# Cross-attention heads in halves of 512 tokens, and cross-attention loops in turns of two pairs of chunks

## The chip, the cores and the metric

The kernel runs on one core of one Trainium2 chip. The metric is the device time of one execution in microseconds, the median of several runs. The engines have queues of their own: TensorE (PE in the profile, its weight loads PEld), VectorE (DVE), ScalarE (ACT), GpSimd (POOL) and SyncE (SP), which issues the transfers.

## The reference, cut to what matters

The reference is a two-layer network on `x` of 16 batches x 64 tokens x 256 (1,024 tokens). Six blocks follow each other: cross-attention with relative positions, latent attention, mixture of experts, masked cross-attention, delta-rule attention with an MLP, and an MLP in blockwise FP4. The change touches the two cross-attentions. Each has 16 heads of 16 dimensions and 1,601 context rows per batch:

```python
q = layernorm(x) @ Wq + bq            # all 1,024 tokens
k, v = ctx @ Wk + bk, ctx @ Wv + bv   # 16 x 1,601 rows
# first: scores also get q . rel_k[clip(j - i, -2, 2)], and the output softmax . rel_v[...]
# second: context rows that mask_BxS2 marks are left out
x = x + softmax((q k^T + ...) / 4) v @ Wo + bo
```

## The kernel before

Both blocks are built by `cross_attention`, the first with `rel`, the second with `mask`. A loop written out in Python goes over the 16 batches; every engine has a `body` for a batch, and their order is kept by semaphores. While batch b is attended, the keys and row maxima of batch b + 1 are made.

The 1,601 context rows are 13 chunks of 128 (`NCH`), taken in pairs c, c + 1: seven "pairs", the last of one chunk. On TensorE a pair has three parts. `scores(c)` writes four banks (1 to 4), a bias of the row maxima first (L934) and then the products of queries and keys (L942); ScalarE reads all four with the exponential (L583, L585) into a slot of `PT`. `project_values(c)` makes the values of a pair (L903) in bank 0; VectorE copies them to a slot of `V` (L729, L733). `attend_values(a)` multiplies the weights of one chunk with the values (L922). `scores` of the next pair waits until ScalarE has read the banks.

The maxima of the next batch come from bf16 keys `kbf`. For each of the four key blocks (about 400 rows, `NKB` = 4) and each of four half groups of heads `maximum(u)` writes two banks, 5 and 6 (L878; for key block 0 of the first attention four table products more, L883), and VectorE reduces them (L702). `maximum(u)` waits until the reduction of u - 1 is through (`max_read`). Some maxima are taken ahead in `headed` (L855, L696); the rest, `LOOPED`, are twelve in the first attention and ten in the second, and the tables `SCORED`, `VALUED` and `PROJECTED` place them between the parts of the loop. Behind the loop `key_block(..., 0)` (L792) makes the first key block of the batch after next. It writes banks 5 and 6 and waits for all maxima:

```python
follows = next_keys(b)
if follows:
    pe.wait_ge(max_read, units(b + 2))
    key_block(*follows, 0)
attend_values(NCH - 1)
```

The loop on TensorE, per pair: scores, a maximum, the attention of the pair before, in one case another maximum, the projection of the next pair, a maximum.

At the head of a stage the layer norm goes over all eight tiles of 128 tokens on VectorE (L90 to L100), with one square root on ScalarE; TensorE makes the keys of batch 0, then transposes all tiles (`ln_tensor`, L178), then makes all queries in four steps of 512 columns (L824). Then `body(-1)` takes the 16 maxima of batch 0, alternating with half key blocks of batch 1. In the first attention their first four need `Dxb`, which GpSimd makes from the queries (L481). Behind them VectorE adds the output bias to the whole of X (L766), then makes the masked queries of batch 1 (L660 to L667). In the second attention the tiles of X are first completed with the picked expert rows (L616), two additions a tile.

## Time and profile before

| what | value |
|---|---|
| median of 3 runs | 2634.69 us (2631.03 to 2641.21) |
| profiled execution, its own time | 2644.9 us |
| its span | 2643.1 us |
| busy: PE, PEld | 2439.4 us (92%), 1761.7 us (67%) |
| busy: DVE, ACT, POOL | 1402.9 us (53%), 986.3 us (37%), 512.5 us (19%) |
| mean granted TensorE clock | 0.962 of full speed |

A time in the rows below is counted from the span's start. "Granted clock" is the share of TensorE's full clock that was granted: 1.00 is 2.4 GHz, 0.50 is 1.2 GHz. The starts of PE's groups are sound, their ends are modelled; so prices on TensorE are read from start to start.

### The profile page before, as it was taken

To read this page: it belongs to the slowest core of one execution; us is meant where nothing else is said; L and a number is where in the kernel's file an instruction comes from. 1 tells how busy PE (TensorE), PEld (TensorE's weight loads), DVE (VectorE), ACT (ScalarE), POOL (GpSimd) and SP (SyncE) were. 2 spreads that over 40 slices of the span, in tenths; PEclk is the share of its full clock that TensorE was granted. 3 is DMA by queue.
4 is the path that set the end of the run, shared out by engine and by line. 5 is a ranking of instruction groups with operands and counts; after the bars stand their busy time and mean duration, and the time that the engine had idled before them with its cause. 6 is when DMAs were issued, how large, how long until landed. Compare 5 with 4: busy or idle time off the path is not lost. (4 is left out here: it accounts for less than half of the span.)

```text
span 2643.1 us, 90979 instructions
## 1 busy us (share of the span) xinstructions
PE 2439.4 (92%) x41473; PEld 1761.7 (67%) x41473; DVE 1402.9 (53%) x2296; ACT 986.3 (37%) x1350; POOL 512.5 (19%) x488
## 2 busy tenths in 40 slices
PE   7999999999998888979999999999788899897898
PEld 3677776776777655647676767677567677776466
DVE  4454554455453562365545554554556666665568
ACT  2333333333332331234444444443433344333223
POOL 2322323323321212311111111110011111111000
PEclk8999999999998789989999999999899999999899
DMA  2111111111111322301111111120100000000200
GB/s 95 27 41 39 29 44 33 33 40 33 33 34 67 125 97 72 96 28 46 33 46 33 46 33 46 33 54 27 55 3 3 3 3 3 4 3 3 84 1 16
DMA packets 56727, 102.18 MB, mean 39 GB/s; under 512 B 10400, under 2 KB 49024, under 8 KB 55024
## 3 DMA queue, kind: packets, MB, share of 16 engines
q1 hardware_dynamic: 54448, 91.25, 11.3%
q8 instruction: 331, 5.42, 0.9%
q0 software_dynamic: 1904, 5.15, 0.5%
q14 instruction: 44, 0.36, 0.0%
HBM read 90.20 MB, written 9.21 MB: 38 GB/s over the span
## 5 line engine op out<-in xcount | busy, mean ns | idle before, releaser
L702 DVE TENSOR_REDUCE x_mx<-banks 128x2 f32<-128x800 f32 (+1 forms) x362 | 357.1, 990 | 420.0 <-PE banks L878 293.3
L903 PE MATMUL banks<-x_wv,x_cT 128*128 128x256 f32 (+1 forms) x1664 | 422.5, 396 | 4.6 <-DVE x_nmb L714 4.6
L792 PE MATMUL banks<-x_cT,x_wk 128*128 128x400 f32 (+1 forms) x1024 | 384.7, 518 | 8.0 <-DMA x_cT<-in_ctx 5.7
L903 PEld LDWEIGHTS banks<-x_wv,x_cT 128*128 128x128 f32 (+1 forms) x1664 | 296.6, 188 | 67.7 <-DVE x_nmb L714 5.8
L583 ACT ACTIVATE x_PT<-banks 128x2048 f32<-128x2048 f32 (+1 forms) x112 | 196.7, 1756 | 339.2 <-PE banks L942 339.2
L585 ACT ACTIVATE x_PT<-banks,x_kbs 128x1024 f32<-128x1024 f32 (+1 forms) x208 | 221.3, 1111 | 232.8 <-PE banks L942 232.8
L792 PEld LDWEIGHTS banks<-x_cT,x_wk 128*128 128x128 f32 x1024 | 189.1, 193 | 139.7 <-issue 26.5
L942 PE MATMUL banks<-x_qbd,x_kT 32*128 32x128 f32 x6656 | 247.6, 273 | 0.0
L942 PEld LDWEIGHTS banks<-x_qbd,x_kT 32*128 32x128 f32 x6656 | 244.0, 185 | 3.5
L922 PE MATMUL banks<-x_PT,x_V 128*32 128x64 f32 (+1 forms) x13312 | 234.5, 221 | 1.6 <-ACT x_PT L585 0.8
L922 PEld LDWEIGHTS banks<-x_PT,x_V 128*32 128x32 f32 (+1 forms) x13312 | 197.2, 110 | 49.8 <-issue 43.0
L450 POOL TENSOR_TENSOR x_kbf<-x_kT,x_mb 128x400 bf16<-128x400 f32 (+1 forms) x128 | 122.2, 958 | 557.1 <-ACT x_kT L513 557.0
L696 DVE TENSOR_REDUCE x_mx<-banks 128x4 f32<-128x1600 f32 (+1 forms) x75 | 136.7, 1823 | 79.0 <-PE banks L855 79.0
L733 DVE COPY x_V<-banks 128x512 f32<-128x512 f32 (+1 forms) x208 | 133.4, 642 | 84.4 <-PE banks L903 84.4
L517 ACT ACTIVATE x_kT<-banks,x_bk 128x65 f32<-128x65 f32 (+2 forms) x192 | 87.4, 492 | 153.4 <-PE banks L792 153.4
L455 POOL CAST x_kbf<-x_kT 128x800 bf16<-128x800 f32 (+2 forms) x80 | 56.9, 723 | 404.2 <-ACT x_kT L517 386.5
L2391 PE MATMUL banks<-d_KQ,d_KB 64*64 64x64 f32 x3584 | 125.3, 220 | 9.8 <-issue 4.7
L2391 PEld LDWEIGHTS banks<-d_KQ,d_KB 64*64 64x64 f32 x3584 | 113.1, 134 | 27.1 <-issue 26.8
L513 ACT ACTIVATE x_kT<-banks,x_kshift 128x400 f32<-128x400 f32 (+1 forms) x128 | 76.1, 595 | 144.9 <-PE banks L792 144.9
L878 PE MATMUL banks<-x_kbf,x_qbf 32*128 32x400 bf16 (+1 forms) x724 | 123.2, 340 | 6.4 <-POOL x_Dxb L481 3.0
L2067 ACT ACTIVATE d_Y<-banks 128x512 f32<-128x512 f32 x96 | 57.4, 598 | 184.2 <-PE banks L2391 184.0
L934 PE MATMUL banks<-x_nmb,x_ones 32*128 32x512 bf16 (+2 forms) x896 | 104.2, 370 | 6.1 <-ACT x_PT L585 2.1
(411 smaller groups left out, 3631.6 us busy)
## 6 DMA issues: line engine op xcount, KB each, us to landing
x_cT<-in_ctx SPq DMA_DIRECT2D x96, 400.0 KB, 3.7
x_cT<-in_ctx SPq DMA_DIRECT2D x32, 401.0 KB, 3.9
e_up<-in_mo_up SPq DMA_DIRECT2D x9, 512.0 KB, 15.9
e_down<-in_mo_down SPq DMA_DIRECT2D x9, 512.0 KB, 15.8
x_mrow<-in_mask_row SPq DMA_DIRECT2D x1, 3202.0 KB, 14.2
t_w<-in_db_w SPq DMA_DIRECT2D x3, 1024.0 KB, 6.9
e_rows<-in_c_unfilled SPq DMA_DIRECT2D x1, 2967.0 KB, 13.6
e_xg<-e_rows SPq DMA_DIRECT2D x23, 129.0 KB, 2.1
```

Source lines behind the costliest of these rows:

```text
L450: pool.tensor_tensor(kbf[:, gg, at], kT[:, 1 - p, gg, at], mb[:, 1 - p, at], ALU.mult).then_inc(kbf_done, 1)
L583: act.activation(out, got, ACT.Exp, scale=HD ** -0.5, bias=0.0).then_inc(exp_done, n2)
L585: act.activation(out[:, :, a], got[:, :, a], ACT.Exp, scale=HD ** -0.5, bias=kbs[0:CHK[c], p, c + a:c + a + 1]).then_inc(exp_done, 1)
L696: dve.reduce_max(mx[:, gg::2, kb], g.PS[:, 1:1 + RT, 0:KBS[kb]], AXX).then_inc(head_read, 1)
L702: dve.reduce_max(mx[:, H0[k]:H0[k] + 3:2, kb], g.PS[:, first:first + 2, 0:KBS[kb]], AXX).then_inc(max_read, 1)
L733: dve.tensor_copy(V[0:VCH[c], c % 6:c % 6 + n2, :, 0:HD], PJ[pb][0:VCH[c], 0:D * n2].rearrange("p (a h d) -> p a h d", a=n2, h=H)).then_in ...
L792: last = pe.matmul(PJ[pb][:, 0:KBS[k]], wk[:, c, gg, :], cT[:, (p + 1) % 2, c, KB0[k]:KB0[k] + KBS[k]], start=c == 0, stop=c == KC - 1)
L878: last = pe.matmul(g.P[first + x][:, 0:KBS[kb]], qbf[rows(r), gg, :, :].rearrange("p i q -> p (i q)"), kbf[rows(r), gg, keys], start=True, ...
L903: last = pe.matmul(PJ[pb][0:VCH[c + k], D * k:D * k + D], cT[:, p, cc, VK0[c + k]:VK0[c + k] + VCH[c + k]], wv[:, cc, :], start=cc == 0, s ...
L922: last = pe.matmul(OT[r:r + 32, S * (h // 4):S * (h // 4) + S], V[0:VCH[c], c % 6, h, :], PT[0:VCH[c], c // 2 % NPT, c % 2, S * h:S * h + ...
L942: last = pe.matmul(SC[r][0:SCH[c + a], at:at + HPT * S], kT[rows(r), p, gg, 128 * (c + a):128 * (c + a) + SCH[c + a]], qbd[rows(r), p, gg, ...
L2391: last = pe.matmul(out, lhs(E[e], hp), rhs(E[e], hp), start=k > 0 or start, stop=True, skip_group_check=True)
```

## The change

Three things change in both attentions.

The loop goes in turns of two pairs. In a turn TensorE takes a maximum, the scores of a pair, the projections of the next two pairs directly behind each other, a maximum, the scores of the second pair, a maximum, and then the attention of the second pair of the turn before and the first pair of this one, four chunks in a row. For that the odd pairs are projected into bank 5 and not bank 0, so they wait for the maximum read there, and the next maximum waits for the copy of the values. `V` gets eight slots (six before) and `PT` three in both attentions (two before in the second). In the first attention the twelfth looped maximum, `LAST`, stands between the loop and the key block.

The head goes in halves of 512 tokens: layer norm, transposes and queries of the first four tiles, then the first maxima, and the transposes and queries of the second half between these maxima. The maxima of batch 0 of the first attention begin with key block 1 (`FIRST`).

The addition of the bias to X moves from behind the maxima of batch 0 to behind the first values copy of batch 0.

```diff
+def ln_half_vector(dve, g, n, m, h, ready=None):
+
+    s = g.sems
+    tiles = range(NT // 2 * h, NT // 2 * h + NT // 2)
+    at = slice(tiles[0], tiles[-1] + 1)
+    moments, root, scaled = (s["ve"], s["sd"], s["rs"]) if h else (s["half_ve"], s["half_sd"], s["half_rs"])
+    done = (n if h else m) + 1
+    for t in tiles:
+        if ready is not None:
+            dve.wait_ge(*ready(t))
+        dve.bn_stats(g.stats[:, t, :], g.X[:, t, :]).then_inc(s["bn"], 1)
+    for t in tiles:
+        dve.wait_ge(s["bn"], 2 * NT * n + NT * h + NT // 2)
+        dve.bn_aggr(g.mv[:, t, :], g.stats[:, t, :]).then_inc(s["bn"], 1)
+    dve.wait_ge(s["bn"], 2 * NT * n + NT * h + NT)
+    dve.tensor_scalar(g.rs[:, at], g.mv[:, at, 1], 1e-5, None, ALU.add).then_inc(moments, 1)
+    dve.wait_ge(root, done)
+    dve.reciprocal(g.rs[:, at], g.sd[:, at]).then_inc(scaled, 1)
+    dve.wait_ge(scaled, done)
+    for t in tiles:
+        dve.tensor_scalar(g.XN[:, t, :], g.X[:, t, :], g.mv[:, t, 0:1], g.rs[:, t:t + 1],
+                          ALU.subtract, ALU.mult).then_inc(s["xn"], 1)
+
+
+def ln_half_root(act, g, n, m, h):
+    s = g.sems
+    at = slice(NT // 2 * h, NT // 2 * h + NT // 2)
+    moments, root = (s["ve"], s["sd"]) if h else (s["half_ve"], s["half_sd"])
+    act.wait_ge(moments, (n if h else m) + 1)
+    act.activation(g.sd[:, at], g.rs[:, at], ACT.Sqrt).then_inc(root, 1)
+
+
...
+        V = sb("V", [128, 8, H, 32])
+        NPT = 3
...
-                self.V = [bank.use(0) for _ in range(0, NCH, 2)] if attend else None
+                self.V = [bank.use(k % 2) for k in range(NPAIR)] if attend else None
                 self.WO = tail and not p
 
...
@@ -349,15 +380,12 @@
         NHD = len(HEADED)
         KP = 2 if mask else 1
         ALL = [(kb, k) for kb in range(NKB) for k in range(4)]
+        FIRST = ALL[4:] + ALL[:4] if rel else ALL
         LOOPED = [(kb, k) for kb, k in ALL if (kb, k % 2) not in HEADED]
-        if mask:
-            SCORED = {2: 1, 4: 3, 6: 5, 8: 7, 10: 9}
-            PROJECTED = {0: 0, 2: 2, 4: 4, 6: 6, 8: 8}
-            VALUED = {}
-        else:
-            SCORED = {2: 1, 4: 3, 6: 6, 8: 8, 10: 10}
-            VALUED = {4: 4}
-            PROJECTED = {0: 0, 2: 2, 4: 5, 6: 7, 8: 9, 10: 11}
+        FRONT = {0: 0, 1: 1, 2: 3, 3: 4, 4: 6, 5: 7, 6: 9}
+        BACK = {1: 2, 3: 5, 5: 8} if mask else {1: 2, 3: 5, 5: 8, 6: 10}
+        LAST = () if mask else (11,)
...
+                    if rel and not attend:
+                        keys(bank, plan, p, 0, (NKB - 1,))
                     if attend:
...
-            keys(Bank(SECT[0][2]), SECT[0][1][0], 1, 0)
+            keys(Bank(SECT[0][2]), SECT[0][1][0], 1, 0, range(NKB - 1 if rel else NKB))
...
+                act.wait_ge(q_full, u + 1)
+                act.activation(qT[:, gg, 512 * t:512 * t + 512], g.P[pb][:, :], ACT.Identity,
+                               bias=bq[:, gg:gg + 1]).then_inc(q_out, 1)
+
             for k in range(NKB):
-                if k == rooted:
-                    ln_root(act, g, n)
+                if k == (NKB - 2 if mask else 0):
+                    ln_half_root(act, g, n, m, 0)
                 if k == 0:
                     act.wait_ge(wk_in, 32)
+                    if not mask:
+                        ln_half_root(act, g, n, m, 1)
+                if k == NKB - 1:
+                    ln_copies(act, g, n, (0, 1))
+                if k == NKB - 1 and rel:
+                    act.wait_ge(w_in, 16 * NLOAD)
+                    query(0, 0)
+                    query(1, 1)
                 key_block(Bank(SECT[0][2]), SECT[0][1][0], 1, k, 0)
-            ln_copies(act, g, n)
-            act.wait_ge(w_in, 16 * NLOAD)
-            for u in range(4):
-                t, gg = divmod(u, 2)
-                act.wait_ge(q_full, u + 1)
-                act.activation(qT[:, gg, 512 * t:512 * t + 512], g.P[u][:, :], ACT.Identity,
-                               bias=bq[:, gg:gg + 1]).then_inc(q_out, 1)
+            if mask:
+                act.wait_ge(w_in, 16 * NLOAD)
+                query(0, 0)
+                query(1, 1)
+                ln_half_root(act, g, n, m, 1)
+
+            def second_half(k, gg):
+                if (k, gg) in ((0, 1), (1, 0)):
+                    ln_copies(act, g, n, (2 + k,), 0)
+                if (k, gg) in ((1, 1), (2, 0)):
+                    query(1 + k, 0)
...
                 if ahead:
                     for k in range(0 if b == 0 else 1, NKB) if attend else ():
-                        key_block(bank, plan, p, k, b + 1)
+                        key_block(bank, plan, p, k, b + 1, None if b else second_half)
+                        if b == 0:
+                            second_half(k, 1)
...
+            if mask:
+                add_picks(range(0, NT // 2))
+            ln_half_vector(dve, g, n, m, 0, (lambda t: (pick_done, 2 * t + 2)) if mask else None)
+            if mask:
+                add_picks(range(NT // 2, NT))
+            else:
+                ln_half_vector(dve, g, n, m, 1)
...
+            if mask:
+                ln_half_vector(dve, g, n, m, 1, lambda t: (pick_done, 2 * t + 2))
...
-                    if later(b) or c >= 6:
-                        dve.wait_ge(av_done, NCH * b + (c - 4 if c >= 6 else 0))
+                    if later(b) or c >= 8:
+                        dve.wait_ge(av_done, NCH * b + (c - 6 if c >= 8 else 0))
...
+                if attend and ahead:
+                    maximum(FRONT[0])
                 if attend:
                     values(0)
+                if b == 0:
+                    dve.wait_ge(bias_out, 1)
+                    dve.wait_ge(g.sems["xn"], NT * (n + 1))
+                    dve.tensor_tensor(g.X[:, :, :], g.X[:, :, :], bo[:, None, :].to_broadcast([128, NT, D]), ALU.add)\
+                       .then_inc(bias_out, 1)
                 if b == B - 1:
                     dve.wait_ge(wo_read, B // 2 - 1)
                     ln_most_moments(dve, g, n + 1, m)
-                for c in range(0, NCH, 2) if attend else ():
-                    if ahead and c in SCORED:
-                        maximum(SCORED[c])
-                    if ahead and c in VALUED:
-                        maximum(VALUED[c])
-                    if ahead and c in PROJECTED:
-                        maximum(PROJECTED[c])
-                    if c + 2 < NCH:
-                        values(c + 2)
+                for k in range(0, NPAIR, 2) if attend else ():
+                    if k and ahead:
+                        maximum(FRONT[k])
+                    for j in (k + 1, k + 2):
+                        if j < NPAIR:
+                            values(2 * j)
+                        if j == k + 1 and j in FRONT and ahead:
+                            maximum(FRONT[j])
+                    scored = min(k + 1, NPAIR - 1)
+                    if ahead and scored in BACK:
+                        maximum(BACK[scored])
+                for u in LAST if attend and ahead else ():
+                    maximum(u)
...
-                        dve.wait_ge(bias_out, 1)
-                        dve.wait_ge(g.sems["xn"], NT * (n + 1))
-                        dve.tensor_tensor(g.X[:, :, :], g.X[:, :, :], bo[:, None, :].to_broadcast([128, NT, D]), ALU.add)\
-                           .then_inc(bias_out, 1)
...
-            for k in range(NKB):
+            for k in range(NKB - 2):
...
-            ln_tensor(pe, g, n)
-            pe.wait_ge(w_in, 16 * NLOAD)
-            xnt_ready(pe, g, n)
-            for u in range(4):
+
+            def query(u, pb):
                 t, gg = divmod(u, 2)
                 for c in range(KC):
-                    last = pe.matmul(g.P[u][:, :], wq[:, c, gg, :], g.XNT[:, c, 512 * t:512 * t + 512],
+                    last = pe.matmul(g.P[pb][:, :], wq[:, c, gg, :], g.XNT[:, c, 512 * t:512 * t + 512],
                                      start=c == 0, stop=c == KC - 1)
                 last.then_inc(q_full, 1)
+
+            if mask:
+                key_block(Bank(SECT[0][2]), SECT[0][1][0], -1, 1, NKB - 2)
+            ln_tensor(pe, g, n, pairs=(0, 1))
+            key_block(Bank(SECT[0][2]), SECT[0][1][0], -1, 1, NKB - 1 if mask else NKB - 2)
+            pe.wait_ge(w_in, 16 * NLOAD)
+            pe.wait_ge(g.sems["xnt"], NT // 2 * n + 2)
+            query(0, 0)
+            query(1, 1)
+            if rel:
+                key_block(Bank(SECT[0][2]), SECT[0][1][0], -1, 1, NKB - 1)
+
+            def second_half(u):
+                if u == 3:
+                    ln_tensor(pe, g, n, pairs=(2,), bank=0)
+                if u == 5:
+                    pe.wait_ge(g.sems["xnt"], NT // 2 * n + 3)
+                    ln_tensor(pe, g, n, pairs=(3,), bank=0)
+                if u == 7:
+                    xnt_ready(pe, g, n)
+                    query(2, 0)
+                if u == 9:
+                    pe.wait_ge(q_out, 3)
+                    query(3, 0)
...
-                        if rel:
-                            pe.wait_ge(dxb_done, 2 * (b + 2))
                         for pb, use in plan.K[NKB - 1] if attend else ():
                             pe.wait_ge(free[pb], bank.value(pb, use))
-                    if u == 0 or order[u - 1][0] < kb:
+                    if u == 0 or order[u - 1][0] != kb:
+                        if rel and kb == 0:
+                            pe.wait_ge(dxb_done, 2 * (b + 2))
                         pe.wait_ge(kbf_done, cast(b + 1, kb))
...
                 def project_values(c):
                     pb = take(bank, plan.V[c // 2])
+                    if pb and ahead:
+                        pe.wait_ge(max_read, units(b + 1) + FRONT[c // 2])
...
+                if b == 0:
+                    pe.wait_ge(q_out, 4)
...
-                    for c in range(0, NCH, 2):
-                        scores(c)
-                        if ahead and c in SCORED:
-                            maximum(SCORED[c])
-                        for a in (c - 2, c - 1) if c else ():
-                            attend_values(a)
-                        if ahead and c in VALUED:
-                            maximum(VALUED[c])
-                        if c + 2 < NCH:
-                            project_values(c + 2)
-                        if ahead and c in PROJECTED:
-                            maximum(PROJECTED[c])
+                    for k in range(0, NPAIR, 2):
+                        if ahead:
+                            maximum(FRONT[k])
+                        scores(2 * k)
+                        for j in (k + 1, k + 2):
+                            if j < NPAIR:
+                                project_values(2 * j)
+                        if k + 1 < NPAIR:
+                            if ahead:
+                                pb, use = plan.V[k + 1]
+                                pe.wait_ge(free[pb], bank.value(pb, use))
+                                maximum(FRONT[k + 1])
+                            scores(2 * k + 2)
+                        scored = min(k + 1, NPAIR - 1)
+                        if ahead and scored in BACK:
+                            maximum(BACK[scored])
+                        for j in (k - 1, k):
+                            for a in (2 * j, 2 * j + 1) if 0 <= j < NPAIR - 1 else ():
+                                attend_values(a)
+                    for u in LAST if ahead else ():
+                        maximum(u)
...
+                        if rel and u == 3:
+                            pe.wait_ge(ds_done, 1)
+                        second_half(u)
```

## Rows read from the trace of the kernel before

**Rows 1.** Windows: stretch, length, busy us by engine, granted clock, DMA share, GB/s.

```profile
256.00:800.00 544.00, 537.77 (x9274) 385.90 (x9272) 271.14 (x337) 199.24 (x219) 160.46 (x130) 1.00 0.13 34
...
40.00:48.00 8.00, 8.00 (x28) 3.31 (x28) 3.64 (x4) 1.09 (x4) 1.26 (x3) 0.50 0.01 2
```

**Rows 2.** Costliest groups on the page: line, tiles, count; busy, mean ns; idle, releaser.

```profile
L702 DVE TENSOR_REDUCE x_mx<-banks 128x2 f32<-128x800 f32 (+1 forms) x362 | 357.1, 990 | 420.0 <-PE banks L878 293.3
```

**Rows 3.** Timeline of TensorE, a batch of the first attention: start, duration, instructions.

```profile
124.05 0.40 PE L934 MATMUL banks<-x_nmb,x_ones 32*128 32x512 bf16 x4 [0.15 <-DVE x_mx L696]
...
127.46 1.99 PE L903 MATMUL banks<-x_wv,x_cT 128*128 128x256 f32 x8
...
129.39 0.34 PE L878 MATMUL banks<-x_kbf,x_qbf 32*128 32x401 bf16 x2
...
131.05 0.34 PE L878 MATMUL banks<-x_kbf,x_qbf 32*128 32x401 bf16 x2
...
131.55 1.10 PE L922 MATMUL banks<-x_PT,x_V 65*32 65x64 f32 x64
...
149.54 0.34 PE L878 MATMUL banks<-x_kbf,x_qbf 32*128 32x400 bf16 x2
...
150.97 0.34 PE L878 MATMUL banks<-x_kbf,x_qbf 32*128 32x400 bf16 x2
...
151.25 1.10 PE L922 MATMUL banks<-x_PT,x_V 128*32 128x64 f32 x64
...
152.28 1.13 PE L903 MATMUL banks<-x_wv,x_cT 128*128 128x256 f32 x4
...
153.34 0.34 PE L878 MATMUL banks<-x_kbf,x_qbf 32*128 32x400 bf16 x2
...
155.20 2.96 PE L792 MATMUL banks<-x_cT,x_wk 128*128 128x401 f32 x8
```

**Rows 4.** Timeline of TensorE, a batch of the masked attention.

```profile
1263.95 1.89 PE L895 MATMUL banks<-x_wo,x_oN 128*128 128x256 f32 x8
...
1265.68 1.89 PE L903 MATMUL banks<-x_wv,x_cT 128*128 128x256 f32 x8
...
1267.50 0.39 PE L934 MATMUL banks<-x_nmb,x_ones 32*128 32x512 bf16 x4
...
1268.72 1.99 PE L903 MATMUL banks<-x_wv,x_cT 128*128 128x256 f32 x8
...
1271.12 0.39 PE L934 MATMUL banks<-x_nmb,x_ones 32*128 32x512 bf16 x4
...
1293.19 0.30 PE L934 MATMUL banks<-x_nmb,x_ones 32*65 32x256 bf16 x4
...
1294.89 2.96 PE L792 MATMUL banks<-x_cT,x_wk 128*128 128x401 f32 x8
```

**Rows 5.** Timeline of TensorE, start of the first attention.

```profile
23.32 1.91 PE L178 MATMUL banks<-ident,XN 128*128 128x128 f32 x16
...
26.21 7.11 PE L824 MATMUL banks<-XNT,x_wq 128*128 128x512 f32 x16 [0.98 <-ACT XNT L162]
...
38.97 0.52 PE L878 MATMUL banks<-x_kbf,x_qbf 32*128 32x401 bf16 x2 [3.03 <-POOL x_Dxb L481]
...
40.41 3.02 PE L792 MATMUL banks<-x_cT,x_wk 128*128 128x401 f32 x4
```

**Rows 6.** Timeline of VectorE, starts of both attentions.

```profile
8.68 2.71 DVE L90 BATCH_NORM_STATS2 ln_stats<-X 128x6 f32<-128x256 f32 x8 [8.68 <-DMA ident<-in_c_ident]
...
12.78 3.10 DVE L100 TENSOR_SCALAR XN<-X,ln_mv,ln_rs 128x256 f32<-128x256 f32 x8
...
61.18 2.29 DVE L766 TENSOR_TENSOR X<-X,x_bo 128x2048 f32<-128x2048 f32 x1
...
1142.78 0.17 DVE L660 COPY x_kbs<-x_kbias 128x13 f32<-128x13 f32 x1 [8.40 <-ACT x_qT L552]
...
1164.20 2.92 DVE L766 TENSOR_TENSOR X<-X,x_bo 128x2048 f32<-128x2048 f32 x1
```

More of the change, by code:

```diff
@@ L77, in __init__ @@
         self.sems = {}
-        for n in ("x_in", "bn", "ve", "sd", "rs", "xn", "tr", "xnt", "most_ve", "most_sd", "most_rs", "y_moments"):
+        for n in ("x_in", "bn", "ve", "sd", "rs", "xn", "tr", "xnt", "most_ve", "most_sd", "most_rs", "half_ve", "half_sd", "half_rs",
+                  "y_moments"):
             self.sems[n] = ctx.enter_context(nc.semaphore("ln_" + n))
@@ L155, in ln_root, with ln_copies @@
     act.activation(g.sd[:, :], g.rs[:, :], ACT.Sqrt).then_inc(s["sd"], 1)
-def ln_copies(act, g, n):
+def ln_copies(act, g, n, pairs=range(NT // 2), bank=None):
     s = g.sems
-    for k in range(NT // 2):
+    for k in pairs:
         act.wait_ge(s["tr"], NT // 2 * n + k + 1)
         act.activation(g.XNT[:, :, 256 * k:256 * k + 256],
-                       g.P[k][:, :].rearrange("p (c n) -> p c n", c=KC), ACT.Copy).then_inc(s["xnt"], 1)
+                       g.P[k if bank is None else bank][:, :].rearrange("p (c n) -> p c n", c=KC), ACT.Copy).then_inc(s["xnt"], 1)
 def ln_scalar(act, g, n):
@@ L168, in ln_scalar, with ln_tensor @@
     ln_copies(act, g, n)
-def ln_tensor(pe, g, n, xn=None):
+def ln_tensor(pe, g, n, xn=None, pairs=range(NT // 2), bank=None):
     s = g.sems
     xn = g.XN if xn is None else xn
-    for k in range(NT // 2):
+    for k in pairs:
         pe.wait_ge(s["xn"], NT * n + 2 * k + 2)
@@ L177, in ln_tensor @@
             for t in (2 * k, 2 * k + 1):
-                last = pe.transpose(g.P[k][:, 256 * c + 128 * (t % 2):256 * c + 128 * (t % 2) + 128],
+                last = pe.transpose(g.P[k if bank is None else bank][:, 256 * c + 128 * (t % 2):256 * c + 128 * (t % 2) + 128],
                                     xn[:, t, 128 * c:128 * c + 128], g.ident[:, :])
@@ L507, in _, with key_block @@
         def _(act):
-            def key_block(bank, plan, p, k, b):
+            def key_block(bank, plan, p, k, b, behind=None):
                 for gg in range(2):
+                    if behind and gg:
+                        behind(k, 0)
                     pb, use = plan.K[k][gg]
@@ L610, in _, with add_picks @@
                 dve.wait_ge(g.sems["x_in"], 32)
-            for t in range(NT) if mask else ():
-                dve.wait_ge(pick_in[t], 16)
-                for k in (0, 1):
-                    if k:
-                        dve.wait_ge(pick_done, 2 * t + 1)
-                    dve.scalar_tensor_tensor(g.X[:, t, :], picks[:, t, k, :], mk.moved.weight[:, k, t:t + 1], g.X[:, t, :],
-                                             ALU.mult, ALU.add).then_inc(pick_done, 1)
-            ln_vector(dve, g, n, ready=(lambda t: (pick_done, 2 * t + 2)) if mask else None)
+            def add_picks(tiles):
+                for t in tiles:
+                    dve.wait_ge(pick_in[t], 16)
+                    for k in (0, 1):
+                        if k:
+                            dve.wait_ge(pick_done, 2 * t + 1)
+                        dve.scalar_tensor_tensor(g.X[:, t, :], picks[:, t, k, :], mk.moved.weight[:, k, t:t + 1], g.X[:, t, :],
+                                                 ALU.mult, ALU.add).then_inc(pick_done, 1)
+            if mask:
[5 more added lines that the diff above has]
+                ln_half_vector(dve, g, n, m, 1)
             dve.wait_ge(w_in, 16 * NLOAD)
@@ L859, in maximum @@
                 def maximum(u):
-                    order = LOOPED if attend else ALL
+                    order = LOOPED if attend else FIRST
                     kb, k = order[u]
@@ L921, in attend_values @@
                         r = 32 * (h % 4)
-                        last = pe.matmul(OT[r:r + 32, S * (h // 4):S * (h // 4) + S], V[0:VCH[c], c % 6, h, :],
+                        last = pe.matmul(OT[r:r + 32, S * (h // 4):S * (h // 4) + S], V[0:VCH[c], c % 8, h, :],
                                          PT[0:VCH[c], c // 2 % NPT, c % 2, S * h:S * h + S], start=c == 0 and h < 4,
```

15 lines of the change are left out of this document (6 added, 9 removed).

## Prediction

> **What bounds the kernel now.** I read the windows first, to see which engine fills the two cross-attentions (R, the first, with relative positions; M, the later masked one), then the timeline of TensorE through one batch of each, then the start of each stage on TensorE and VectorE. The reader is to see four things. In the steady batches TensorE is busy for 537.77 of 544 us at a granted clock of 1.00 [rows 1]. So a batch costs what TensorE's queue takes from start to start, waits included. I write S for the scores of a pair of chunks, P for the projection of its values, X for one "maximum" of a half head-group, A for "attend_values" of a pair, K for the key block at the end. An X followed by an X is no matter of TensorE: the second starts 1.43 us after the first [rows 3], because both use the same two banks and VectorE has to read the first in between, 990 ns a time [rows 2], with a hand-over on each side. Third, the score banks give a floor: in M the second S starts 3.62 us after the first [rows 4], since its four banks are read out by ScalarE in between. Fourth, the stage starts hold waits of their own [rows 5, 6].
>
> **The loops.** The change removes no arithmetic; it regroups it. Prices, start to start: S with its table products to P 3.41, P to X 1.93, X with table products to X 1.66 and such an X to A 0.50, X to X 1.43, X to A 0.28, A to P 1.03, half a P to X 1.06 [rows 3]. S to P without an X is 1.22 [rows 4]. What does not occur before is P behind P. The nearest row: eight passes of the same size stood between neighbours of the same tile shape for 1.73 us (the output product ahead of P), against 1.93 with a change of shape on both sides [rows 3, 4]. So a double P is 1.93 + 1.73 = 3.66; its bounds are 3.46 (no edge at all) and 3.86 (nothing saved). A double A lies between 2.06 and 1.86 by the same 0.20; I take 1.97. X to P in the shared bank is new too: P now has to wait until VectorE has read the X ahead of it, so it is the X to X wait, 1.43, or at most the 1.66 of the slower kind; I take 1.45.
>
> [...]
>
> R, one batch from the end of its first P to K, after: X 0.50, S 3.41, PP 3.66, X to X 1.66, then X 0.50 and A 1.03 but not before the read, so 1.66, X 0.50, S to P 1.22, PP 3.66, X to X 1.43, X to A 0.28, AA 1.97, X to P 1.45, one and a half P 1.73 + 1.06 = 2.79, X to X 1.43, 0.28, AA 1.97. Then the tail, where there is no projection left to lie between the maxima: X, the short S and X 1.43 (bound by the read), X and A 1.31 but not before the read, so 1.43, and the last X, which the change puts directly ahead of K. K writes the banks that X used and waits for all maxima, so another 1.45 of which only some 0.3 is work. Before, a short S and an A lay over that read. Sum 32.18. Before: 155.20 - 124.05 = 31.15, plus the 0.15 of idle in front [rows 3], 31.30. So **+0.88 us a batch**, in the 14 batches that have a K behind them: **+12.3 us**. What stands behind the waiting K on TensorE is only the last A and the small products of the next batch; VectorE, ScalarE and GpSimd get their next input later by the same amount and nothing of theirs becomes the bound.
>
> M, same way: X to P 1.45, PP 3.66. The first turn has a single A, so the next S is bound by ScalarE: floor 3.62, with an X in front 3.72 (estimate: some 0.1 of the X is not hidden). S to P 1.22, PP 3.66, X to X, A, AA 3.68 and X to P 1.45, together 5.13, one and a half P 2.79, then 3.72 to the short S (the X, X, AA path gives 3.68, ScalarE's floor 3.72), short S to K 1.70 [rows 4]. Sum 27.05, against 1294.89 - 1267.50 = 27.39 [rows 4]. **-0.34 us a batch**, 15 batches: **-5.1 us**. M has ten looped maxima, not twelve, and none just ahead of K, which is the whole difference to R.
>
> Bounds of the loops: if PP, AA and X to P all go to their upper ends, each batch gets 0.6 + 0.2 + 0.4 = 1.2 longer, if all to their lower ends about 0.9 shorter. I take half of either for the range, since they need not go together: some 13 us up or down over 29 batches.
>
> A third V slot pair and a third PT slot in M cost nothing: they only take waits away from copies that had none on the path. No DMA is added or moved past another on any queue.
>
> **The heads.** The second half of the transposes (four 128-token pairs took 1.91 us) and of the queries (7.11 us for four) moves from ahead of the first X into the loop of the first maxima [rows 5]. That is 0.96 + 3.55 = 4.5 us of TensorE work that moves and stays: in that loop TensorE, not VectorE, is the limit. So the gain is in waits alone.
>
> R: the first X no longer waits 3.03 us for GpSimd's tables, since key block 1 comes first [rows 5]. The add of 2.29 us on X leaves VectorE's chain to the first batch [rows 6] and goes behind the first values copy, where the 3.41 us S covers it; without that cover it would cost its 2.29. TensorE's clock: from 40 to 48 us it was granted 0.50, the 1.2 GHz level, after that wait [rows 1], and a half key block took 3.02 us [rows 5] where half of a K at full clock is under 1.5 (a whole one: 2.96 [rows 3]). Two such halves and the maxima between them give back about 3.7 if the wait is gone and the clock stays up. Against it: ScalarE now takes both square roots before the first key copies. The second root needs half the normalisation (3.10 / 2) and half the moments (2.71 / 2) [rows 6] behind the first, so key copies start about 2.6 us later and TensorE's second key block with them. And ScalarE copies the transposes behind key block 2, so TensorE waits for its first query about 1.0 longer than now (0.98 [rows 5]). Sum: -3.0 - 2.3 - 3.7 + 2.6 + 1.0 = **-5.4 us**, between -9 (the second root hidden) and -1 (a clock drop in the longer wait before the queries).
>
> M: VectorE sat 8.40 us until queries were out [rows 6]; now it works through, with one more root trip and half-size steps, about 1.5. So -6.9. Against it: the moved 4.5 us of TensorE work lie partly beside that wait today and then lie wholly in the loop, which costs between 0 and 4.5; I take 1.2, nearer to 0, because most of the queries are still running when VectorE is free again. The add of 2.92 [rows 6] leaves the chain, of which about 0.5 comes back, since M's first S is short: -2.4. While VectorE works through the second half TensorE runs out of work, as in R before the change, and the clock may fall; half of R's 3.7: +1.9. Sum **-6.2**, between -8 and -2.
>
> **Total** on the profiled execution (2643.1 span, 2644.9 its own time, 10.2 above the median): 12.3 - 5.1 - 5.4 - 6.2 = -4.4, thus 2640.5 there and **2630.3** against the median of 2634.69. A difference of 0.5%, 13 us, is about what a measurement of this kernel tells from none.
>
> **The rivals.** [...] Chance 0.2, most of it at the half-way end. [...]
> (b) The clock falls in R's tail: from the short S to K TensorE works only about 2.4 of 4.3 us. If it drops to 1.2 GHz in a batch, the K behind it (2.9 us) takes twice as long. Slower by 0.5% once the drop comes in (13 + 4.4) / 2.9 = 6 of the 14 batches; in all 14, +41, 2671. For it: the low clock in 40 to 48 us, behind an idle of 3.03 [rows 1, 5]; against it: no gap in the tail is longer than 1.2 us. 0.1.
> (c) Grouping saves nothing and X to P costs the slow 1.66: +1.2 a batch, 29 batches, +35 - 4, 2666; half of it 2648. 0.12. [...]
> (d) The heads bring nothing, since the waits only move: 2642. 0.08.
> (e) The forecast, 2621 to 2642. 0.5.
>
> **Numbers.** (a) lies mostly under 2621.5, as does a little of (e)'s edge: faster by over 0.5% 0.2. (b) and most of (c): slower 0.2. The rest 0.6. The range leaves out the far half of (a) and of (b) and (c): 2613 to 2651.
>
> **What would show it.** R's batch about 0.9 us longer, with TensorE idle 1.2 us directly before K on VectorE's last maximum; M's about 0.3 shorter, with some 0.9 us before its third S on ScalarE. PP at 3.6 to 3.7. First X of R near 35 (38.97 - 3.0 - 4.5 + 2.6 + 1.0); in M the copy at 1142.78 some 7 us earlier and the first X close behind. No add on X between the last maximum and the first batch's mask. The forecast is wrong if PP or AA come far off, if the granted clock in the loops leaves 1.00, or if the first X does not come earlier.

## The result, and the profile after

| | us |
|---|---|
| before, median of 4 runs | 2634.28 (2631.03 to 2641.21) |
| after, median of 4 runs | 2677.37 (2667.08 to 2681.29) |
| ratio | 1.0133, 95% interval 1.0105 to 1.0161 |
| profiled execution after, its span | 2680.7, 2678.9 (before 2644.9, 2643.1) |

Slower by 1.3%, where no change was forecast and the range ended at 2651. I went through the trace by the start of ScalarE's copy of a batch's result, which stands once in each batch. The heads gained: R's first batch ends 5.4 us earlier; from the first picked rows to the end of M's first batch it takes 90.3 us instead of 97.1. The loops lost: 13 batches of R take 673.2 us instead of 637.9, 14 batches of M 629.4 instead of 612.9. The stretches that the change doesn't touch differ by +4.7 us (between R and M) and -8.2 us (behind M) in the two profiles.

The windows that answer to [rows 1], and three short ones:

```profile
256.00:800.00 544.00, 517.24 (x8569) 373.96 (x8568) 259.69 (x317) 189.03 (x214) 156.25 (x129) 0.98 0.12 34
40.00:48.00 8.00, 8.00 (x34) 3.79 (x33) 5.13 (x6) 3.61 (x8) 0.97 (x3) 1.00 0.01 2
298.00:300.00 2.00, 2.00 (x6) 1.65 (x5) 0.00 (x0) 1.43 (x1) 0.00 (x0) 0.50 0.43 92
360.00:362.00 2.00, 2.00 (x4) 1.01 (x4) 0.36 (x2) 0.00 (x0) 0.00 (x0) 0.50 0.03 8
716.00:724.00 8.00, 6.91 (x45) 3.20 (x41) 1.81 (x4) 0.97 (x4) 0.00 (x0) 0.50 0.12 42
```

In R's loop TensorE is now busy 517 of 544 us, and at some places its granted clock is 0.50. In the head (40 to 48 us) the clock stays up, as forecast. The traces give the clock as a share and not in GHz. In this trace bf16 passes of 128 columns (L1454) mostly start 56 ns apart at 1.00 and 107 ns at 0.50, so 2.3 and 1.2 columns a ns (an estimate; 2.4 and 1.2 GHz agree with it if a column takes one cycle); the float32 passes of a P (256 columns, L996) start 216 and 427 ns apart. What TensorE waited for in the loops (total us, times, longest), first R (106 to 780 us), then M (1238 to 1868 us):

```profile
PE banks L861 <- DVE x_mx L764: 14.2, 13, 1.1
PE banks L1035 <- issue: 11.0, 8, 2.4
PE banks L969 <- DVE x_mx L764: 5.4, 10, 0.5
PE banks L969 <- issue: 1.1, 1, 1.1
PE banks L1015 <- issue: 0.6, 2, 0.3
```

```profile
PE banks L1035 <- issue: 6.6, 5, 2.3
PE banks L1027 <- ACT x_PT L636: 5.3, 14, 0.4
PE banks L1015 <- issue: 4.8, 9, 1.0
PE banks L1027 <- issue: 1.7, 2, 1.1
PE banks L969 <- issue: 1.0, 1, 1.0
PE banks L996 <- issue: 0.7, 1, 0.7
```

The waits for VectorE ahead of the key block (1.09 us, 13 times) and for ScalarE were forecast. "Issue" was not: TensorE stands still and waits for nothing that the profile shows. In the loops before there is one such idle, of 0.2 us. The batch that answers to [rows 3]:

```profile
122.38 3.72 PE L996 MATMUL banks<-x_wv,x_cT 128*128 128x256 f32 x16
126.03 0.34 PE L969 MATMUL banks<-x_kbf,x_qbf 32*128 32x401 bf16 x2
...
136.46 1.99 PE L1015 MATMUL banks<-x_PT,x_V 128*32 128x64 f32 x128
138.39 0.34 PE L969 MATMUL banks<-x_kbf,x_qbf 32*128 32x400 bf16 x2
138.40 0.55 PE L1027 MATMUL banks<-x_nmb,x_ones 32*128 32x512 bf16 x4
138.62 0.99 PE L1035 MATMUL banks<-x_qbd,x_kT 32*128 32x128 f32 x23
141.78 0.59 PE L1035 MATMUL banks<-x_qbd,x_kT 32*128 32x128 f32 x9 [2.16 <-issue]
...
151.69 0.34 PE L969 MATMUL banks<-x_kbf,x_qbf 32*128 32x400 bf16 x2
153.12 2.96 PE L861 MATMUL banks<-x_cT,x_wk 128*128 128x401 f32 x8 [1.09 <-DVE x_mx L764]
```

The prices are the forecast's: double P 3.65 us (3.66), double A 1.93 (1.97), last maximum to keys 1.43 (1.45). But the scores at 138.62 stop after 23 of 32 passes, in the middle of a group with no wait in it, and go on 2.16 us later. They stop at other passes in other batches, or not at all, so batches of one kind take between 49.15 and 53.53 us.

**Where they stop.** I counted TensorE's instructions up to each idle, as they stand in the trace in the order of their starts. After, there are 85,069: 41,473 weight loads and as many products (one of each is a pass), 1,903 semaphore instructions and 220 others of its sequencer. The trace has two passes for each float32 product of the program (the 64 products of a double A are the x128 at 136.46) and one for each bf16 product (the two of a maximum are the x2 at 138.39). Some of the idles ("shifted" is the kernel of experiment 5), with the count's remainder on division by 256:

```
kernel   start us  idle us  batch  instructions before  mod 256
after R    141.78     2.16      0                 3010      194
after R    296.61     2.30      3                 8129      193
after R    761.24     2.40     12                23490      194
after M   1358.71     1.45     18                36801      193
after M   1775.76     0.84     27                51650      194
shifted R  158.52     1.41      0                 3521      193
shifted R  357.87     2.54      4                 9923      195
```

All 11 idles of R and all 18 of M have a remainder of 193 to 195, and so have all 169 "issue" idles in the loops of the eleven traces of this case. So in these loops TensorE stops at the edges of blocks of 256 instructions. The profile's queue of instructions (packets, MB, share), before and after, fits:

```profile
q8 instruction: 331, 5.42, 0.9%
q8 instruction: 332, 5.44, 0.8%
```

Each of these packets has 16,384 bytes, that is 64 for each of 256 instructions, and the count (84,902 instructions before, 85,069 after) gives 331 and 332 blocks, one for each packet. In the loops before, only one edge shows an idle (0.25 us at 450.11 us, remainder 193).

**Theory 1:** blocks arrive at a limited rate, and the regrouped loop uses one up faster. A double A alone is 256 instructions in 1.93 us, with a maximum and scores close behind. From edge to edge I counted 2.5 to 2.8 us at such places (106 to 310 us); before, where an A stood between projections, 3.4 at the shortest and mostly 5 to 6 (112 to 260 us). **Rivals:** the heads lose (A); the idles come without regard to the grouping (B); context loads in the way of the instruction packets are the whole cause (C), or transfers have nothing to do with it (D); they belong to certain batches or places (E); it needs the double P or the maxima's waits (F).

### The profile page after: what moved, and what is told of

Its sections match the earlier page's. It is cut to its first block and busy times, and to the rows that moved or that the text cites. A ratio compares the mean times of both kernels' runs of the same rounds, so it can differ in the third digit from the quotient of the medians.

```text
span 2678.9 us, 91134 instructions
## 1 busy us (share of the span) xinstructions
PE 2428.5 (91%) x41473; PEld 1775.7 (66%) x41473; DVE 1414.4 (53%) x2300; ACT 984.3 (37%) x1352; POOL 511.5 (19%) x488
## 5 line engine op out<-in xcount | busy, mean ns | idle before, releaser
L996 PE MATMUL banks<-x_wv,x_cT 128*128 128x256 f32 (+1 forms) x1664 | 401.5, 393 | 7.8 <-DVE x_nmb L776 4.3
L996 PEld LDWEIGHTS banks<-x_wv,x_cT 128*128 128x128 f32 (+1 forms) x1664 | 308.0, 190 | 72.2 <-issue 12.8
L1035 PE MATMUL banks<-x_qbd,x_kT 32*128 32x128 f32 x6656 | 254.5, 273 | 18.5 <-issue 18.5
L1015 PE MATMUL banks<-x_PT,x_V 128*32 128x64 f32 (+1 forms) x13312 | 225.5, 221 | 9.8 <-issue 9.4
## 6 DMA issues: line engine op xcount, KB each, us to landing
e_rows<-in_c_unfilled SPq DMA_DIRECT2D x1, 2967.0 KB, 14.5
```

Source lines behind the costliest of these rows:

```text
L996: last = pe.matmul(PJ[pb][0:VCH[c + k], D * k:D * k + D], cT[:, p, cc, VK0[c + k]:VK0[c + k] + VCH[c + k]], wv[:, cc, :], start=cc == 0, s ...
L1015: last = pe.matmul(OT[r:r + 32, S * (h // 4):S * (h // 4) + S], V[0:VCH[c], c % 8, h, :], PT[0:VCH[c], c // 2 % NPT, c % 2, S * h:S * h + ...
L1035: last = pe.matmul(SC[r][0:SCH[c + a], at:at + HPT * S], kT[rows(r), p, gg, 128 * (c + a):128 * (c + a) + SCH[c + a]], qbd[rows(r), p, gg, ...
```

## The experiments

**1. The heads alone** (loops, tables and buffers of before).

```diff
-                    for k in range(0, NPAIR, 2):
-                        if ahead:
-                            maximum(FRONT[k])
-                        scores(2 * k)
+                    for c in range(0, NCH, 2):
+                        scores(c)
+                        if ahead and c in SCORED:
+                            maximum(SCORED[c])
...
```

> The heads of the change with the loops of the kernel before. Theory 1 (TensorE's instructions arrive in blocks of 256, and the changed loops use up a block in 2.5 us where the loops before took about 5, so the loss is in the loops alone): TensorE idles on 'issue' for under 1 us in both loops, as before, and only the heads count: R's first batch ends 5.4 us earlier as in the changed kernel, M's head gives 2 to 6 more, in all 2622 to 2627 us. Rival A (the loss comes with the heads, by their half-size steps and their place in VectorE's and ScalarE's queues): 2640 or more. Rival B (nothing of the loss is settled by where the groups stand): irregular 'issue' idles of over 10 us in the loops here too.

Measured: 2632.05 us against 2644.64 of the kernel before on the same chip, ratio 0.9942 (0.9925 to 0.9959). The kernel before takes some 10 us more here than on the chip of the result, so here and below the ratio counts. "Issue" is 0.2 us in each loop, and the batches are those of before (48.27 and 49.83 us in R). The loss isn't the heads': A falls, and B.

**2. The loops alone** (the other half of the diff, on the heads of before).

> The regrouped loops with the heads of the kernel before. Theory 1 (blocks of 256 instructions used up too fast in the regrouped loops): all of the loss and none of the gain, 2675 to 2695 us, with 10 us or more of 'issue' idle on TensorE in each loop, each at the edge of a block. Rival A (the heads lose): within 15 us of the kernel before, 2630 to 2650.

Measured: ratio 1.0198 (1.0182 to 1.0214), 2698.72 us. "Issue" is 14.8 us in R and 14.5 in M. Loss and gain add up: 1.98% - 0.58% = 1.40%, against 1.33% for both.

**3. The two A of a turn parted.**

```diff
                         for j in (k + 1, k + 2):
                             if j < NPAIR:
                                 project_values(2 * j)
+                            if j == k + 1 < NPAIR and k:
+                                for a in (2 * k - 2, 2 * k - 1):
+                                    attend_values(a)
...
-                        for j in (k - 1, k):
+                        for j in (k,) if k + 1 < NPAIR else (k - 1, k):
```

> The changed kernel with the two attend_values of a turn parted: the earlier pair stands between the turn's two projections, the later one where it was. The projections no longer stand back to back. Theory 1: no 256 instructions in a row take less than some 4 us any more, so the 'issue' idles go from 13 and 15 us to under 3 in each loop; each batch pays 0.6 us for the parted projections, and M's scores wait for ScalarE by up to 0.9 us in two places a batch (floor 3.62 us). R then 10 to 20 us shorter than in the changed kernel, M between 15 shorter and 10 longer; in all 2640 to 2675. Rival C (the idles come from transfers that are in the way, whatever the order): 'issue' idles of 10 us or more in each loop as in the changed kernel.

Measured: 2681.54 us, ratio 1.0138 (1.0123 to 1.0153). All that TensorE waited for in R and in M:

```profile
PE banks L861 <- DVE x_mx L764: 14.2, 13, 1.1
PE banks L1027 <- ACT x_PT L634: 6.4, 26, 0.3
...
PE banks L1027 <- ACT x_PT L636: 16.9, 39, 0.6
PE banks L969 <- DVE x_mx L764: 2.8, 13, 0.2
```

No "issue" idle is left, and batches of one kind are equal to 0.02 us (R 50.46 and 52.24, M 44.87 and 46.61) but for two in R where the clock fell and one in M. That is theory 1's. But the time didn't fall: this order pays 2.2 to 2.4 us a batch in R and 1.9 in M, against before. Of that 0.5 us in R and 1.2 in M are scores that wait for ScalarE; the price of the parted projections wasn't measured by itself. R's 13 batches are 3.1 us shorter than in the changed kernel, where I expected 10 to 20.

**4. Short context loads** (`KBS[k]` tokens become 8 in the destination and the source of the load in the loop).

> The changed kernel in which the context loads inside both loops bring 8 tokens of each key block instead of 400 (the rest of the tile keeps the context of the first batches, so all later batches compute with stale keys and values). Queues, waits and instructions stay. Theory 1 in its narrow form (a block used up in 2.5 us is too fast, by itself): 'issue' idles stay at the same edges but get shorter, at most 1 us each, since a block's packet is no longer behind a load; some 3 to 8 us per loop are left. Rival C (the loads in the way of the instruction blocks are the whole cause): no 'issue' idle over 0.2 us is left, and the time falls by 20 us or more. Rival D (the idles have nothing to do with transfers): idles and time as in the changed kernel, 2670 to 2682.

Measured in one run: 2672.04 us (before, on the same chip, 2644.64). The changed kernel's own runs spread from 2667 to 2681, so this time decides nothing. "Issue" in R's loop:

```profile
PE banks L1035 <- issue: 6.5, 8, 1.2
...
PE banks L969 <- issue: 1.2, 1, 1.2
PE banks L1015 <- issue: 1.1, 3, 0.4
```

The idles stay at the same instructions (all 11 of R and 16 of 18 in M). In R 8.8 us are left of 12.8, the longest 1.24 us instead of 2.40; in M 13.4 of 14.9, the longest 1.59 instead of 2.31. I expected 3 to 8 us in each loop and none over 1 us, so the loads do less than I thought, and C falls. D falls by the instruction packets, whose transfers are in the trace: at seven edges of the changed kernel's loops the next packet starts only 1.96 to 2.70 us after the edge, behind 360 to 410 KB of context loads; with short loads it starts 0.74 to 1.56 us after the same edges. So the loads stretch some of the idles and hardly cause any: with short loads two of the 29 are gone and three are new.

**5. The stream shifted by 128 instructions**, once.

```diff
+                for j in range(32 if rel else 0):
+                    pe.matmul(OT[:, 0:8], bvx[:, j % 4, :], wo[:, j % 4, 0:8], start=True, stop=True)
                 for j in range(4):
```

> The changed kernel with 32 small products (128 TensorE instructions with their weight loads) added once, ahead of R's first batch; their results are overwritten. Everything behind them stands 128 instructions later in TensorE's stream. Theory 1: all 'issue' idles still fall on the edges of blocks of 256, so they are found 128 instructions away from where they were, in other batches and other places of a batch (in the changed kernel 141.78, 241.35, 251.51, 296.61 us, half a batch position each), about as many and as long as before: 8 to 18 us in each loop, R's batches again of very different lengths but not the same ones. Rival E (the idles belong to certain batches or places of the loop, by what the other engines or transfers do there): the same batches are long as in the changed kernel.

Measured in one run: 2685.36 us (before, on the same chip, 2634.87). The nine idles of R's loop have remainders of 193 to 195 again (table above), so they moved in the program: batch 3, with 2.30 us in the changed kernel, has none; batch 4, with none, has 2.54. E falls. They sum to 10.3 us in R and 17.0 in M, so the shift doesn't rid the loops of them.

**6. Small products by themselves**, ahead of R's first batch.

```diff
+                for j in range(512 if rel else 0):
+                    pe.matmul(OT[32 * (j % 4):32 * (j % 4) + 32, 0:64], bvx[:, j % 4, 0:32], wo[:, j % 4, 0:64],
+                              start=True, stop=True, skip_group_check=True)
```

> The kernel with the heads alone, and 512 more products of the shape of attend_values (1,024 passes, with their weight loads 2,048 instructions, eight blocks of 256) in one run ahead of R's first batch; their results are overwritten. It measures by itself how fast TensorE's instructions come. Issued as fast as in attend_values (128 passes in 1.97 us) they take 15.8 us. Theory 1: they come more slowly than that, about one block in 2.5 to 3.5 us, so 20 to 28 us, with an 'issue' idle of 0.5 to 1.5 us at every block's edge. Rivals C and E (no limit of the supply as such): 15.8 us or little more, no idle at regular distances.

```profile
41.02 1.99 PE L928 MATMUL banks<-x_wo,x_bvx 128*32 128x64 f32 x128 [1.47 <-issue]
44.76 1.99 PE L928 MATMUL banks<-x_wo,x_bvx 128*32 128x64 f32 x128 [1.75 <-issue]
48.49 1.99 PE L928 MATMUL banks<-x_wo,x_bvx 128*32 128x64 f32 x128 [1.75 <-issue]
51.96 1.99 PE L928 MATMUL banks<-x_wo,x_bvx 128*32 128x64 f32 x128 [1.47 <-issue]
55.42 1.99 PE L928 MATMUL banks<-x_wo,x_bvx 128*32 128x64 f32 x128 [1.47 <-issue]
```

There is the disputed quantity: TensorE runs exactly 128 passes, 256 instructions, in 1.99 us and stands still for 1.47 to 1.75. **A block comes every 3.46 to 3.74 us**, a little slower than expected. The packets in the same stretch (37.5 to 59 us) are one for each edge:

```profile
q8 instruction: 6, 0.10, 1.8%
```

Each starts 1.0 to 1.3 us after TensorE has begun a block, takes 0.9 to 1.2 us, and TensorE goes on 1.3 to 1.5 us behind its end; these three make up the 3.46 to 3.74 us. In the changed kernel all 29 idles of the two loops end 0.9 to 1.6 us behind the end of a packet, so it is the next block that TensorE waits for. Of the blocks in the two loops 4 of 171 take less than 3.46 us before (the shortest 3.26), and 44 of 172 after, idles left out (the shortest 2.24); 27 of the 44 end in an idle. The other 17 fit too: their packets started earlier (from 0.5 us ahead of the edge to 1.0 behind it) and ended 1.2 to 2.1 us ahead of the next.

**7. The double A alone**, on the kernel of experiment 1, with the eight slots of `V` and three of `PT`.

```diff
-                        for a in (c - 2, c - 1) if c else ():
+                        for a in range(c - 4, c) if c and c % 4 == 0 else ():
```

> The kernel with the heads alone and the loops of the kernel before, but attend_values of two pairs of chunks held together: none behind the second scores, two pairs behind the third, and so on (with the fourth pair of value slots and the third slot of exponentials that it needs). Projections, maxima and keys stay where they were. Theory 1: this alone is enough; a block is used up in about 2.5 us around each double group, so 8 us or more of 'issue' idle come in each loop and batches of unequal length; slower than the heads alone by 15 to 40 us, 2640 to 2670 on a chip that needs 2634 for the kernel before. Rival F (it needs the back-to-back projections, or the maxima's waits): no idles, and 0.1 us less for each double group, 1 us less to 10 us less than the heads alone.

Measured: 2661.43 us against 2634.87, ratio 1.0104 (1.0073 to 1.0136), some 1.6% slower than the heads alone (the two ratios compared). F falls, but my number for the idles (8 us or more in each loop) does too. R (104 to 790 us), then M (1215 to 1830 us):

```profile
PE banks L994 <- DVE x_V L801: 6.6, 26, 0.3
PE banks L1013 <- issue: 2.9, 4, 1.2
...
PE banks L1025 <- ACT x_PT L642: 8.6, 13, 1.1
PE banks L994 <- DVE x_V L801: 6.3, 25, 0.3
PE banks L1013 <- issue: 3.7, 5, 1.6
```

"Issue" is 3.5 us in R and 5.1 in M; projections that wait for the copies of values, and scores for ScalarE, cost as much or more. So the double A is enough for idles at the edges, and the whole of them comes only with what else the turn puts around it.

**8. R's last A and the small products behind it ahead of the key block.**

```diff
-                    if follows:
+                    if follows and mask:
                         pe.wait_ge(max_read, units(b + 2))
                         key_block(*follows, 0)
                     attend_values(NCH - 1)
...
+                    if follows and not mask:
+                        pe.wait_ge(max_read, units(b + 2))
+                        key_block(*follows, 0)
```

> The changed kernel with, in R alone, the last attend_values and the small products behind it put ahead of the next batch's key block, so that they stand between the last maximum and the keys. The prediction's term (1.45 us from the last maximum to the keys, of which 1.09 us is idle, in 14 batches) is on the path: they fill the idle and R's batches get 1.0 to 1.1 us shorter, 14 to 16 us in all, and the clock no longer falls in the tail (2 or 3 batches, 1.5 to 4 us each); 'issue' idles stay. Time 2655 to 2665 on a chip that needs 2634 for the kernel before, ratio 1.006 to 1.010. Rival: what waits moves elsewhere (to the exponentials of the last chunk, or to the next batch's keys): R's batches as long as in the changed kernel, ratio 1.012 or more.

Measured: 2656.84 us, ratio 1.0073 (1.0047 to 1.0100). The tail of a batch:

```profile
651.42 0.34 PE L969 MATMUL banks<-x_kbf,x_qbf 32*128 32x400 bf16 x2
651.69 0.65 PE L1015 MATMUL banks<-x_PT,x_V 128*32 128x64 f32 x32
652.16 1.05 PE L1120 MATMUL banks<-x_Ej,x_rdv 128*32 128x256 f32 x16
653.14 2.96 PE L861 MATMUL banks<-x_cT,x_wk 128*128 128x401 f32 x8
```

The idle ahead of the keys is filled, and the shortest batch is 47.80 us (49.15 before the edit, 48.27 in the kernel before). The wait was on the path. The clock still falls at four places of R's loop, each time at or behind an "issue" idle and no longer in the tail.

**9. Half of the instructions in the same order.**

```diff
-                    for h in range(H):
+                    for h in range(0, H, 2 if c else 1):
```

> The changed kernel with the order, the loads and the waits as they are, but attend_values makes the products of every second head only (all heads in the first chunk), so half of the weighted values are left out. A double group is 128 instructions, not 256. Theory 1 (a block of 256 instructions comes in 3.46 us at best, as the run of small products alone showed): the densest stretch, double group with the maxima and scores around it, now needs more than 3.5 us for 256 instructions, so hardly an 'issue' idle is left (under 2 us in each loop), every second batch has the same length within 0.2 us, and each batch gets 2 to 3 us shorter for the work left out besides: some 2560 to 2590 us. Rivals (the idles belong to the order, the banks or the waits, not to the number of instructions): 'issue' idles of 8 us or more in each loop stay, batches stay of unequal length.

```profile
134.07 1.21 PE L1035 MATMUL banks<-x_qbd,x_kT 32*128 32x128 f32 x32
135.27 0.34 PE L969 MATMUL banks<-x_kbf,x_qbf 32*128 32x400 bf16 x2
135.54 1.98 PE L1015 MATMUL banks<-x_PT,x_V 128*32 128x64 f32 x64
137.45 0.34 PE L969 MATMUL banks<-x_kbf,x_qbf 32*128 32x400 bf16 x2
```

Measured in one run: 2628.56 us, where the kernel before takes 2644.30. I expected 2560 to 2590 and a shorter double group; it isn't shorter: 64 passes take 1.91 us where 128 took 1.93. That makes it the better control: order and durations are the changed kernel's, only the number of instructions is halved there. No "issue" idle is left in either loop, and batches of one kind are equal: R 49.10 and 50.89 us, but for three that take 1.6 to 1.7 more where the clock fell in the tail, and M 42.61 and 44.35 to 0.1 us.

## Why the prediction was wrong, point by point

**The step that failed** is the first: "a batch costs what TensorE's queue takes from start to start, waits included". The sum over groups had no term for the instructions themselves, and no bound for it. Each price was read between neighbours that left the blocks time to arrive, and a sum of such prices takes for granted that they still do when the groups are dense. The runs showed instead that a run of small products gets a block of 256 instructions every 3.46 to 3.74 us, while the new groups use one up in some 2.5 us.

**Loops, the term as forecast.** +0.88 us a batch in R: where no idle fell, 49.15 against 48.27 in one kind of batch and 50.93 against 49.83 in the other; 49.10 and 50.89 in experiment 9. -0.34 in M: in experiment 9 -0.36 (42.61 against 42.97) and -0.35 (44.35 against 44.70). So where instructions arrive in time the row sum was right to 0.05 us in M and in the kind of R's batches that it was read from, and 0.2 us too small in R's other kind. One bound is added up wrongly: half of 1.2 us over 29 batches is 17 us and not 13; the measured time lies outside either way.

**Loops, what it left out.** R's 13 batches: +35.4 us, of which 13 x 0.88 = 11.4 were forecast, 12.8 are visible "issue" idles, and about 10 (estimate: half of each stretch at 0.50, 20.5 us together) are the clock, which fell at four places, three of them right behind an "issue" idle. M's 14 batches: +16.4 instead of -4.8; 14.9 are visible "issue" idles, and one clock fall (1764 to 1770 us) takes 1.7. The 5 us that the regrouping gives in experiment 9 are not to be seen beside them; that they went in stops too short to show, since the ends of passes are modelled, is only argued.

**R's head: right.** -5.4 forecast, 111.40 to 106.03 us measured. The first maximum starts at 35.55 (near 35 forecast), the wait for the queries is 1.75 us (0.98 before, 1.0 more forecast), a half key block takes 1.61 instead of 3.02 [rows 5]. That the sum comes out to a tenth is luck: with the heads alone the batch ends 5.7 us earlier, and the changed kernel's first batch holds an idle of 0.88 us. Of the rows behind this:

```profile
26.64 3.67 PE L891 MATMUL banks<-XNT,x_wq 128*128 128x512 f32 x8 [1.75 <-ACT XNT L195]
...
35.55 0.51 PE L969 MATMUL banks<-x_kbf,x_qbf 32*128 32x400 bf16 x4
36.00 1.61 PE L861 MATMUL banks<-x_cT,x_wk 128*128 128x401 f32 x4
```

**M's head: right in kind, too small.** -6.2 forecast; with undisturbed loops (experiment 1) the end of the first batch comes 86.9 us behind the first picked rows instead of 97.1, -10.3. The mis-sized term is VectorE's wait: I priced the 8.40 us [rows 6] and not the 3.68 us that VectorE then waited for the first maximum, of which 0.44 is left (before, then after):

```profile
1147.28 3.89 DVE L702 TENSOR_REDUCE x_mx<-banks 128x2 f32<-128x802 f32 x4 [3.68 <-PE banks L878]
1171.16 0.99 DVE L764 TENSOR_REDUCE x_mx<-banks 128x2 f32<-128x802 f32 x1 [0.44 <-PE banks L969]
```

The clock term had the wrong sign: it was priced at +1.9. In the kernel before, the clock falls behind an idle of 4.60 us, and TensorE makes the transposes and the first of the queries at a granted clock of 0.53 (1130 to 1141 us); in the changed kernel it stays up from 1152 to 1195 us. In the changed kernel two "issue" idles and a clock fall in the first batch leave -6.8.

**The rivals.** (a), that fewer changes of shape count for all, with 1.0 us a batch, didn't come: no run shows the 1.0; in experiment 9 M's batches are 0.36 and 0.35 us shorter than before, and a double P takes 3.65 us, as priced from the 0.20 of its edges. (b) came, but was small by itself (a K takes 5.72 us at 0.50, at 718.23, and 2.96 at 1.00): one of the changed kernel's four falls stands in the tail without an "issue" idle ahead of it, and with no "issue" idle left R's clock falls in two of the 13 batches of experiment 3 and three of experiment 9, at 1.6 to 1.7 us each. (c) fails on its reasons: double P takes 3.65 us and X to P 1.52 (experiment 9), where 3.66 and 1.45 were forecast. The far ends of (b) and (c), 2671 and 2666, are the nearest numbers, and neither names the cause. (d) falls with experiment 1. What happened was none of the five.

Of the versions that do all of the work, the heads alone are the fastest, 0.58% under the kernel before. The 3.46 us are three parts in a row (experiment 6). Why a packet starts only some 1.1 us after the edge, and why TensorE goes on only some 1.4 us behind its end, stays open: nothing here varies the fetch itself.

## What to carry to other kernels

Count instructions as well as time: where TensorE runs products of some 15 ns a pass (128 in 1.99 us here), sum the instructions, weight loads and second float32 passes included, over any 3.5 us of the new order (a block came in 3.46 us at best in experiment 6), and compare with 256; more than that is a warning and not yet a stop (27 of 44 such blocks ended in one here). Grouping equal small work drew it together here, away from the long products (a double P is 32 instructions in 3.65 us), and an idle that the profile gives to nothing is a reason to look at its place in the program: one remainder in all cases settled here what no timeline view said. An edit with two parts should be priced and run as two; here the good half was hidden by the bad one.

## What was not expected of the hardware

- Instructions reach TensorE in blocks of 256, one in 3.46 to 3.74 us when it waits for nothing else: 1.0 to 1.3 us from an edge to the start of the next packet, 0.9 to 1.2 for the packet, 1.3 to 1.5 until TensorE goes on; 128 passes of 128x32 weights and 64 columns need 1.99 us, so such a run stands still 42 to 47% of the time.
- With full context loads R's longest stop is 2.40 us, with short ones 1.24 (M 2.31 and 1.59).
- 64 passes that write two of the four groups of 32 output rows took 1.91 us, as long as 128 passes that write all four (1.93). (A head's products write one of the four groups; leaving out every second head leaves two.) Why they take as long was not shown.
